# A decoder layer on one Trainium2 core: earlier weights, more store slots, and a value buffer inside x

## The chip, the cores and the metric

One core of a Trainium2 chip runs the whole program. Its engines are TensorE (PE in the rows; PEld is its weight load), VectorE (DVE), ScalarE (ACT), GpSimd (POOL) and SyncE (SP), each with an instruction queue of its own, and 16 DMA engines that serve all queues. The engines wait for one another by semaphores. The metric is the device time of one execution in microseconds (us).

## The reference

A batch of 4 sequences of 1024 tokens with 256 channels goes through one decoder layer, float32, layer norm behind each part:

```python
x = layernorm(x + attn(x))          # 16 heads of 16 channels, rotary positions, softmax over 1024 keys
x = layernorm(x + xattn(x, ctx))    # 16 heads of 64 channels over 77 context tokens of 192 channels
x = layernorm(x + ffn(x))           # 8-bit tokens, ternary weights, 1024 hidden channels, 3-tap convolution, silu

# attn
qkv = x @ qkv_w.T + qkv_b
q, k = rotary(q), rotary(k)         # x * cos + swapped(x) * sin, swapped: channel pairs exchanged
out = softmax(q k^T * 0.25) v  @ proj_w.T + proj_b
# xattn: softmax((x Wq)(ctx Wk)^T / 8) (ctx Wv) Wo + bo
# ffn: weight w -> clip(round(w * s), -1, 1) / s with s = 1 / mean(|w|)
```

Queries and keys of the self-attention are kept as three bfloat16 parts whose sum is the float32 value. For the cross-attention the kernel forms the products Wq (ctx Wk)^T and (ctx Wv) Wo once for each batch element, so that tokens meet only these.

## The kernel before, in words

The program has three stages, each a block that all engines enter and leave together: `attention_inputs`, `self_attention`, `token_layers`. Inside a block the order on each engine is that of the code, and every transfer is on the queue of the engine that issues it: SP's or GpSimd's.

**attention_inputs.** First a loop over 16 tiles (4 batch elements x 4 tiles of 128 channels: two of queries, two of keys; all 1024 tokens). For a tile TensorE forms the projection and a fourth of the values. ScalarE adds the bias (`plain`). GpSimd issues two transfers that write `plain` with its channels exchanged to `swapped` (2 x 256 KB). VectorE multiplies by the tables cos and sin (they lie in the tile `x`), adds (`rot`) and forms with ScalarE the three parts; `third_part` is its last operation on a tile. ScalarE copies the values to one of two buffers `v_ext` (`take_values`), and SP stores them as `v_rows` (272 KB) and the parts as `parts` (3 x 256 KB). From tile 6 to 11 SP also reads back pieces of queries and keys of the first head group into `q0` and `k0` (4 x 64 KB a tile). Between the swapped rows of two tiles GpSimd issues the loads of later inputs (`later_inputs(n)`); after the last tile it loads the second head group, 24 pieces of 64 KB, into `num` and `inv`.

Then 32 steps in which TensorE forms a pair of score blocks whose maxima VectorE takes (`max_pair`, `take_max`; after 16 of them `turn_rows`, whose result SP stores into `q0`, `store_max_rows`), and between them the cross-attention: 8 steps of keys and values, 8 steps of **query products** (two each; ScalarE copies them to a store slot `qk_out`, SP stores a slot as `cross_qk`, 616 KB) and 16 steps of **value products** (two each; slot `vo_out`, stored as `cross_rows` every second step, 616 KB from 77 partitions). A slot is filled again when its store has landed.

**self_attention.** 16 head groups, one after another: scores, exponentials, products with the values `v[gl % 2]`. The values of a group are loaded while the group before runs; the first ones at the head of the stage. In the last batch element `prepare_projection(gl)` loads what the token layers begin with, x among it; GpSimd adds `proj_b` to x, VectorE multiplies `num` by `inv`, the reciprocal sums. SP's program for a group ends with `store_sums` of its second half, then `prepare_projection`.

**token_layers.** Output projections, cross-attention and the feed-forward part for one batch element after another.

## Time and profile before

| | us |
|---|---|
| time, median of 3 runs (1647.43 to 1648.62) | 1647.64 |
| time of the profiled execution | 1647.76 |
| its span, first to last instruction | 1646.0 |
| TensorE busy in it | 1328.9 (81%) |
| VectorE busy | 1323.1 (80%) |
| ScalarE busy | 900.6 (55%) |
| GpSimd busy | 422.3 (26%) |

Busy times are of the whole span; the stages differ. attention_inputs ends at 213 us, self_attention at 930. All times of rows below are from the start of the span.

### The profile page before, as it was taken

How to read it: one execution, taken by the hardware profiler on the slowest of the kernel's cores; microseconds unless marked ns; L12 is line 12 of the kernel's file. 1: busy time of each engine (PE TensorE's matmuls, PEld its weight loads, DVE VectorE, ACT ScalarE, POOL GpSimd, SP SyncE). 2: the span in 40 equal slices, each digit the busy share in tenths (PEclk: the TensorE clock that was granted, in tenths of full speed). 3: DMA queues.
4: the chain of work that ended last, by engine and by line, in shares of the span. 5: the costliest groups of instructions: out<-in, count | busy, mean ns of one | idle time of the engine just before them, and what ended most of it. 6: DMA issues, size and time to landing. Idle time of an engine off the chain costs nothing. (4 is left out here: it accounts for less than half of the span.)

```text
span 1646.0 us, 22477 instructions
## 1 busy us (share of the span) xinstructions
PE 1328.9 (81%) x6745; PEld 595.1 (36%) x6758; DVE 1323.1 (80%) x2185; ACT 900.6 (55%) x1004; POOL 422.3 (26%) x415
## 2 busy tenths in 40 slices
PE   8847679998999989999899778877777777786632
PEld 4424212221222222222222346655554455554411
DVE  5976579997999979999997357689778986878566
ACT  3453457775777757777678412366225722772270
POOL 2350000000000000000100244265646555547246
PEclk9978879999999999999999989998899889888756
DMA  5994532111122222222102220400030000000000
GB/s 200 378 324 144 170 100 66 49 51 41 39 53 51 53 55 53 53 52 52 48 20 59 88 61 1 139 1 0 31 108 26 0 31 31 26 1 0 26 0 25
DMA packets 94657, 111.41 MB, mean 68 GB/s; under 512 B 33448, under 2 KB 72360, under 8 KB 94024
## 3 DMA queue, kind: packets, MB, share of 16 engines
q1 hardware_dynamic: 88872, 91.42, 18.6%
q0 software_dynamic: 5664, 18.53, 3.3%
q8 instruction: 58, 0.95, 0.2%
q14 instruction: 63, 0.52, 0.1%
HBM read 65.20 MB, written 36.04 MB: 62 GB/s over the span
## 5 line engine op out<-in xcount | busy, mean ns | idle before, releaser
L871 DVE TENSOR_REDUCE halves<-self_for_max 128x1 f32<-128x512 f32 x960 | 614.7, 685 | 27.8 <-PE self_for_max L787 21.1
L929 ACT ACTIVATE self_probs<-self_scores 128x1024 f32<-128x1024 f32 x512 | 496.1, 1021 | 204.6 <-PE self_scores L803 204.5
L823 PE MATMUL self_acc<-self_probs,self_v 128*32 128x512 f32 x2048 | 280.5, 613 | 2.1 <-issue 1.5
L1174 PE MATMUL tok_y_ps<-tok_vo,tok_pT 128*128 128x256 f32 (+1 forms) x640 | 161.7, 412 | 30.7 <-DVE tok_rp L1448 28.8
L856 POOL TENSOR_TENSOR x<-x,proj_b 128x2048 f32<-128x2048 f32 x1 | 4.5, 4517 | 595.0 <-DMA x<-in_x 595.0
L1174 PEld LDWEIGHTS tok_y_ps<-tok_vo,tok_pT 128*128 128x128 f32 (+1 forms) x640 | 132.5, 210 | 63.2 <-DVE tok_rp L1448 26.2
L1130 PE MATMUL tok_s_ps<-tok_qk,tok_rT 128*128 128x462 f32 (+1 forms) x384 | 142.9, 523 | 5.4 <-DVE tok_e L1472 3.3
L803 PE MATMUL self_scores<-self_q,self_k 112*128 112x512 bf16 x512 | 134.0, 382 | 1.3 <-DMA self_q<-self_max_rows_t 0.7
L1290 ACT COPY tok_pT<-tok_t_ps 128x512 f32<-128x512 f32 (+1 forms) x96 | 46.4, 514 | 147.6 <-PE tok_t_ps L1159 146.7
L1159 PE MATMUL tok_t_ps<-ident,tok_e 128*128 128x128 f32 x320 | 56.5, 319 | 84.4 <-POOL tok_e L1376 56.2
L787 PE MATMUL self_for_max<-self_k,self_q 48*128 48x512 bf16 x512 | 100.0, 387 | 13.2 <-DVE halves L871 13.2
L1382 POOL TENSOR_TENSOR tok_cv<-tok_side,tok_cv 128x1024 f32<-128x1024 f32 x32 | 79.6, 2487 | 93.0 <-ACT tok_side L1301 92.8
L1130 PEld LDWEIGHTS tok_s_ps<-tok_qk,tok_rT 128*128 128x128 f32 x384 | 73.9, 194 | 67.5 <-issue 59.8
L1376 POOL TENSOR_TENSOR tok_e<-tok_e,tok_csum 128x1232 f32<-128x1232 f32 x32 | 78.4, 2449 | 62.9 <-DVE tok_csum L1482 62.9
L787 PEld LDWEIGHTS self_for_max<-self_k,self_q 48*128 48x128 bf16 x512 | 24.5, 92 | 176.9 <-DVE halves L871 173.5
L1410 POOL TENSOR_TENSOR tok_g<-tok_g,tok_rows 128x2048 f32<-128x2048 f32 x16 | 74.4, 4671 | 16.6 <-ACT tok_rows L1316 16.6
L1159 PEld LDWEIGHTS tok_t_ps<-ident,tok_e 128*128 128x128 f32 x320 | 40.7, 160 | 103.0 <-issue 42.6
L803 PE MATMUL self_scores<-q,k 112*128 112x512 bf16 x256 | 70.0, 398 | 6.2 <-SPq L762 5.9
L1297 ACT ACTIVATE tok_cv<-tok_hs,conv_b,tok_taps_dq 128x1024 f32<-128x1024 f32 x32 | 39.5, 1235 | 55.8 <-DVE tok_hs L1516 55.5
L803 PE MATMUL self_scores<-num,inv 112*128 112x512 bf16 x256 | 67.2, 385 | 1.4 <-DMA num<-self_max_rows_t 1.4
L823 PEld LDWEIGHTS self_acc<-self_probs,self_v 128*32 128x32 f32 x2048 | 40.8, 108 | 68.2 <-issue 64.9
L803 PEld LDWEIGHTS self_scores<-self_q,self_k 112*128 112x128 bf16 x512 | 38.7, 98 | 71.4 <-issue 21.5
(173 smaller groups left out, 1928.0 us busy)
## 6 DMA issues: line engine op xcount, KB each, us to landing
parts<-qkv_part SPq DMA_DIRECT2D x48, 256.0 KB, 6.9
qkv_swapped<-qkv_plain POOLq DMA_DIRECT2D x32, 256.0 KB, 4.8
self_q<-parts SPq DMA_DIRECT2D x96, 64.0 KB, 2.7
self_k<-parts SPq DMA_DIRECT2D x96, 64.0 KB, 2.4
cross_qk<-qkv_part SPq DMA_DIRECT2D x8, 616.0 KB, 3.5
cross_rows<-qkv_swapped SPq DMA_DIRECT2D x8, 616.0 KB
tok_qk<-cross_qk SPq DMA_DIRECT2D x4, 1232.0 KB, 5.5
tok_vo<-cross_rows SPq DMA_DIRECT2D x4, 1152.0 KB, 8.4
```

The lines of the kernel that those rows point to most:

```text
L787: mm = nc.tensor.matmul(for_max[:, (MAXIMA * gl + 2 * n + odd) % 3], q[gl][rows, half, h, tile * P:(tile + 1) * P], k[gl][rows, h, keys * ...
L803: mm = nc.tensor.matmul(scores[:, pair, odd], k[gl][0:KT_ROWS, h, tile * P:(tile + 1) * P], q[gl][0:KT_ROWS, half, h], start=True, stop=True)
L823: mm = nc.tensor.matmul(acc[VW * h:VW * (h + 1)], value_columns(gl, tile, h), probs[:, step % 4, h], start=(tile == 0), stop=(tile == 7), ...
L871: nc.vector.tensor_reduce(halves[:, half, at, keys:keys + 1], for_max[:, (MAXIMA * gl + m) % 3], AX.X, ALU.max).then_inc(max_taken, 1)
L929: nc.scalar.activation(probs[:, step % 4, 2 * pair:2 * pair + 2], scores[:, pair], ACT.Exp, scale=float(D) ** -0.5).then_inc(exp_done, 1)
L1130: mm = nc.tensor.matmul(s_ps[:, j, 0:n], rT[:, c, k * P:(k + 1) * P], qk[:, c, BH * S * j:BH * S * j + n], start=(c == 0), stop=(c == CC - 1))
L1159: mm = nc.tensor.transpose(t_ps[:, chunk % 2, j % 4 * P:(j % 4 + 1) * P], e[:, k % 2, j * P:(j + 1) * P], ident[:])
L1174: mm = nc.tensor.matmul(y_ps[:], pT[rows, k % 2, j], vo[rows, j], start=(j == 0), stop=(j == JT - 1))
L1290: nc.scalar.copy(pT[:, k % 2, 4 * chunk:4 * chunk + n].rearrange("p j n -> p (j n)"), t_ps[:, chunk % 2, 0:n * P]).then_inc(s["pT_taken"], 1)
L1376: nc.gpsimd.tensor_tensor(heads, heads, csum[:, k % 2].unsqueeze(2).to_broadcast([P, H, S]), ALU.mult).then_inc(s["pn_done"], 1)
L1382: nc.gpsimd.tensor_tensor(cv[:, m % 2], side[:], cv[:, m % 2], ALU.add).then_inc(s["c2_done"], 1)
L1410: nc.gpsimd.tensor_tensor(g[part], g[part], rows[:, part[2]].unsqueeze(1).to_broadcast([P, FT // 2, HALF]), ALU.mult).then_inc(s["u_done"], 1)
```

## The change

Five edits. (1) The loads of the feed-forward weights, the context and the cross-attention's key and value weights are issued behind the swapped rows of tiles 0, 1 and 2; the projection's inputs behind tile 5; wqT behind tile 12. (2) The query products get three store slots, in the memory of `rot` and `rest`, for two in `part`; the value products four, in `swapped` and `plain`, for two in `swapped`. (3) SP stores the turned maxima behind the first store of value products. (4) The buffer `v[0]` of the self-attention is now the first part of the tile `x`; the first values are loaded into it in attention_inputs, when the tables are no longer needed, and x itself is loaded by `prepare_projection(3)`. GpSimd's addition and VectorE's product wait for all of the projection's inputs. (5) Some semaphores are merged.

```diff
+def value_slot(u):
+    return u["x"][:].rearrange("p k n -> p (k n)")[:, 0:V_SIZE]
...
-        rot = sb("rot", [P, 2, L])
-        rest = sb("rest", [P, 2, L])
+        rot_rest = sb("rot_rest", [P, 4, L])
+        rot, rest = rot_rest[:, 0:2], rot_rest[:, 2:4]
...
-        qk_out = of_parts[:, HC * KEYS:HC * KEYS + 2 * NB * QUAD].rearrange("p (s b n) -> p s b n", s=2, b=NB)
+        qk_out = rot_rest[:].rearrange("p m l -> p (m l)")[:, 0:QS * NB * QUAD].rearrange("p (s b n) -> p s b n", s=QS, b=NB)
...
-        vo_out = swapped[:].rearrange("p m l -> p (m l)").rearrange("p (s h n) -> p s h n", s=2, h=HC)
+        vo_out = [a.rearrange("p m l -> p (m l)").rearrange("p (s h n) -> p s h n", s=2, h=HC)[:, st]
+                  for a in (swapped[:], plain[:]) for st in range(2)]
...
+            sp.wait_ge(products_done, 2 * TILES)
+            for n in range(2):
+                sp.wait_ge(v_out[n], 16 * 2)
+            load_values(sp, t, value_slot(u), 0, 0, first_v_in)
             for st in range(2 * HG):
-                if st == ROWS_AT:
-
-                    sp.wait_ge(turned, 3)
-                    store_max_rows(sp, u["q0"], max_rows_t, 0, rows_out)
...
             for st in range(2 * NB):
                 b, first = st // 2, st % 2 * HC
+                if st == 1:
+
+                    sp.wait_ge(turned, 3)
+                    store_max_rows(sp, u["q0"], max_rows_t, 0, rows_out)
...
+                if n == 0:
+                    act.wait_ge(tile_done, TILES)
-                if c == 0 and st >= 2:
-                    act.wait_ge(qk_stored[st % 2], 16 * (st // 2))
+                if c == 0 and st >= QS:
+                    act.wait_ge(qk_stored[st % QS], 16 * (st // QS))
...
-                if n == 5:
+                if n == 0:
                     load(w_raw[:, 0].rearrange("p (c n) -> p c n", c=CC), by_chunk(t["w1T"]), ffn_in)
-                if n == 6:
+                if n == 1:
                     load(w_raw[:, 1].rearrange("p (c n) -> p c n", c=FT), by_chunk(t["w2T"]), ffn_in)
-                if n == 9:
+                if n == 2:
                     load(ctxT[:], by_chunk(t["ctxT"], CK), small_in)
                     load(wk[:], by_chunk(t["wk"], CK), small_in)
-                if n == 10:
                     load(wv[:], by_chunk(t["wv"], CK), small_in)
-                if n == 11:
+                if n == 5:
                     load(u["projT"][:], by_chunk(t["projT"]), projection_in)
...
-                if n == 14:
+                if n == 12:
                     load(wqT[:], by_chunk(t["wqT"]), products_in)
...
-        v = [sb(f"v{n}", [P, KT * HG * (D + 1) + VW - D - 1], F32) for n in range(2)]
+        v = [value_slot(u), sb("v1", [P, V_SIZE], F32)[:]]
...
-                                     (u["taps"][:], t["taps"]), (u["conv_b"][:], t["conv_b"]),
-                                     (u["x"][:], t["x"][0].rearrange("(k p) n -> p k n", p=P))):
+                                     (u["taps"][:], t["taps"]), (u["conv_b"][:], t["conv_b"])):
...
+                if gl == 3:
+
+                    sp.wait_ge(pv_done, 16 * (NG * NB - 1) + 4)
+                    sp.dma_start(u["x"][:], t["x"][0].rearrange("(k p) n -> p k n", p=P)).then_inc(projection_in, 16)
...
-            load_v(0, 0, True)
+            sp.sem_inc(v_in[0], 16)
...
-            pool.wait_ge(projection_in, 64)
+            pool.wait_ge(projection_in, 64 + HEADS_LOAD)
```

GpSimd's queue in the tile loop before, from the swapped rows of tile 3 (L510 and L511, two transfers a tile) on; up to there it holds nothing else (L473 is a load):

```order
L510 DMA qkv_swapped<-qkv_plain 64x1024
L511 DMA qkv_swapped<-qkv_plain 64x1024
L510 DMA qkv_swapped<-qkv_plain 64x1024
L511 DMA qkv_swapped<-qkv_plain 64x1024
L473 DMA num<-in_xT 128x2x1024
L510 DMA qkv_swapped<-qkv_plain 64x1024
L511 DMA qkv_swapped<-qkv_plain 64x1024
L473 DMA qkv_w_raw<-in_w1T 128x2x1024
```

And of the change, from tile 0 on (L532 and L533 are the two transfers of swapped rows, L496 a load):

```order
L532 DMA qkv_swapped<-qkv_plain 64x1024
L533 DMA qkv_swapped<-qkv_plain 64x1024
L496 DMA qkv_w_raw<-in_w1T 128x2x1024
L532 DMA qkv_swapped<-qkv_plain 64x1024
L533 DMA qkv_swapped<-qkv_plain 64x1024
L496 DMA qkv_w_raw<-in_w2T 128x8x256
L532 DMA qkv_swapped<-qkv_plain 64x1024
L533 DMA qkv_swapped<-qkv_plain 64x1024
L496 DMA qkv_ctxT<-in_ctxT 96x2x308
L496 DMA qkv_wk<-in_wk 96x2x1024
L496 DMA qkv_wv<-in_wv 96x2x1024
```

Five loads stand between the swapped rows of tiles 0 to 3, where there was none; before, the first of them, w1T, came behind tile 5, and the load of xT ahead of it.

SP's queue from the last tile's stores to the head of self-attention, before:

```order
L234 DMA parts<-qkv_part 128x1024 x3
L251 DMA cross_qk<-qkv_part 128x4x308 x5
L89 DMA q<-qkv_max_rows_t 2x16x32 x4
L251 DMA cross_qk<-qkv_part 128x4x308 x3
L257 DMA cross_rows<-qkv_swapped 77x8x256 x8
L114 UNCONDITIONAL_BRANCH
L690 UNCONDITIONAL_BRANCH
L707 DMA self_v<-v_rows 128x8x68
L77 DMA self_q<-parts 16x4x512
```

And of the change (L103 is the load of the first values):

```order
L248 DMA parts<-qkv_part 128x1024 x3
L103 DMA x<-v_rows 128x8x68
L265 DMA cross_qk<-qkv_rot_rest 128x4x308 x8
L275 DMA cross_rows<-qkv_swapped 77x8x256
L89 DMA q<-qkv_max_rows_t 2x16x32 x4
L275 DMA cross_rows<-qkv_swapped 77x8x256
L275 DMA cross_rows<-qkv_plain 77x8x256 x2
L275 DMA cross_rows<-qkv_swapped 77x8x256 x2
L275 DMA cross_rows<-qkv_plain 77x8x256 x2
L129 UNCONDITIONAL_BRANCH
L710 UNCONDITIONAL_BRANCH
L77 DMA self_q<-parts 16x4x512
```

The first values now come ahead of all stores of products, the eight stores of query products follow without a break, and the maxima (L89) stand between the first and the second store of value products.

SP's queue at the border from self-attention to the token layers, from the last two stores of sums on, before:

```order
L720 DMA attn<-self_sums 16x512
L722 DMA den<-self_sums 1x512
L630 UNCONDITIONAL_BRANCH
L1068 UNCONDITIONAL_BRANCH
L1097 DMA tok_sums<-den 128x128
L1080 DMA tok_qk<-cross_qk 128x2464
L1086 DMA tok_vo<-cross_rows 128x9x256
L1088 DMA tok_vo<-cross_rows 80x256
```

And of the change (L777 is the load of x):

```order
L737 DMA attn<-self_sums 16x512
L739 DMA den<-self_sums 1x512
L777 DMA x<-in_x 128x8x256
L651 UNCONDITIONAL_BRANCH
L1088 UNCONDITIONAL_BRANCH
L1117 DMA tok_sums<-den 128x128
L1100 DMA tok_qk<-cross_qk 128x2464
L1106 DMA tok_vo<-cross_rows 128x9x256
L1108 DMA tok_vo<-cross_rows 80x256
```

The load of x is the stage's last transfer; before, it was issued at the end of the last batch element's first group.

## Rows read from the trace of the kernel before

**Rows 1.** Windows, first stage: length, busy us of each engine, granted clock, DMA share, GB/s

```profile
25.00:30.00 5.00, 5.00 (x17) 2.88 (x17) 4.60 (x5) 1.90 (x3) 1.00 (x2) 1.00 0.27 105
...
40.00:60.00 20.00, 19.61 (x60) 10.90 (x58) 19.19 (x18) 10.59 (x13) 6.66 (x11) 1.00 1.02 383
...
80.00:100.00 20.00, 17.61 (x50) 10.71 (x51) 16.20 (x15) 14.79 (x18) 4.02 (x7) 0.91 1.02 342
...
100.00:120.00 20.00, 1.55 (x8) 1.02 (x6) 14.14 (x13) 7.80 (x9) 17.92 (x30) 0.66 1.01 304
```

**Rows 2.** Timeline of tile loop: start us, us, engine, line, tiles, idle before

```profile
33.42 1.22 DVE L550 TENSOR_TENSOR qkv_part<-qkv_rest,qkv_part 128x1024 bf16<-128x1024 f32 x1
...
39.29 1.22 DVE L550 TENSOR_TENSOR qkv_part<-qkv_rest,qkv_part 128x1024 bf16<-128x1024 f32 x1
...
117.55 0.58 ACT L410 COPY qkv_v_ext<-qkv_v_ps 128x512 f32<-128x512 f32 x1 [9.87 <-DMA v_rows<-qkv_v_ext]
...
130.04 0.56 PE L324 MATMUL qkv_v_ps<-qkv_abs_sum,qkv_ones 128*128 128x2 f32 x2 [28.48 <-ACT qkv_v_ext L410]
...
130.54 2.50 DVE L550 TENSOR_TENSOR qkv_part<-qkv_rest,qkv_part 128x1024 bf16<-128x1024 f32 x2
```

**Rows 3.** Waits of ScalarE, first 230 us: us in total, times, longest us

```profile
ACT qkv_v_ext L410 <- DMA v_rows<-qkv_v_ext: 37.5, 9, 9.9
```

**Rows 4.** DMA issues, 40 to 95 us: KB each, median us to landing

```profile
qkv_w_raw<-in_w1T POOLq DMA_DIRECT2D x1, 1024.0 KB, 10.3
```

**Rows 5.** Query products: timeline, then DMA view of 155 to 172 us, 40 slices

```profile
155.13 1.25 ACT L440 COPY qkv_part<-qkv_v_ps 128x616 f32<-128x616 f32 x2 [0.93 <-PE qkv_v_ps L350]
...
156.69 1.25 ACT L440 COPY qkv_part<-qkv_v_ps 128x616 f32<-128x616 f32 x2 [0.31 <-PE qkv_v_ps L350]
...
171.97 2.73 SPq L89 DMA_DIRECT2D q<-qkv_max_rows_t  x4
...
178.26 1.25 ACT L440 COPY qkv_part<-qkv_v_ps 128x616 f32<-128x616 f32 x2 [7.53 <-DMA cross_qk<-qkv_part]
...
GB/s 0 39 0 0 0 180 359 365 313 365 362 368 362 293 0 0 0 281 362 371 357 113 122 365 354 371 273 0 244 365 362 368 145 0 0 0 0 0 0 0
...
cross_qk<-qkv_part SPq DMA_DIRECT2D x5, 616.0 KB, 3.6
```

**Rows 6.** Value products: timeline, then DMA view of 183 to 214 us, 40 slices

```profile
180.17 0.58 ACT L449 COPY qkv_swapped<-qkv_v_ps 77x512 f32<-77x512 f32 x1 [0.66 <-PE qkv_v_ps L361]
...
182.31 0.58 ACT L449 COPY qkv_swapped<-qkv_v_ps 77x512 f32<-77x512 f32 x1 [0.70 <-PE qkv_v_ps L361]
...
195.47 1.06 ACT L449 COPY qkv_swapped<-qkv_v_ps 77x512 f32<-77x512 f32 x2 [0.28 <-PE qkv_v_ps L361]
...
196.81 1.06 ACT L449 COPY qkv_swapped<-qkv_v_ps 77x512 f32<-77x512 f32 x2 [0.28 <-PE qkv_v_ps L361]
...
213.39 0.17 POOL L850 MEMSET self_v<- 128x15 f32 x2 [93.56 <-POOLq L114]
...
GB/s 0 0 188 223 233 192 95 189 205 243 110 205 223 247 110 1 42 197 226 244 234 221 235 223 5 110 197 234 242 221 230 240 155 0 169 217 230 196 3 0
```

**Rows 7.** Into the token layers: one DMA issue, timeline, GpSimd multiplies of L1376

```profile
x<-in_x SPq DMA_DIRECT2D x1, 1024.0 KB, 5.7
...
812.18 4.52 POOL L856 TENSOR_TENSOR x<-x,proj_b 128x2048 f32<-128x2048 f32 x1 [595.00 <-DMA x<-in_x]
...
928.25 0.27 SPq L722 DMA_DIRECT2D den<-self_sums  x1
...
929.95 0.10 POOL L1359 MEMSET tok_minus_half<- 128x1 f32 x1 [113.25 <-POOLq L630]
...
962.05 2.23 DVE L1564 TENSOR_TENSOR num<-num,inv 128x2048 f32<-128x2048 f32 x1
...
962.21 4.16 POOL L1376 TENSOR_TENSOR tok_e<-tok_e,tok_csum 128x1232 f32<-128x1232 f32 x1 [13.51 <-DVE tok_csum L1482]
...
L1376 POOL TENSOR_TENSOR tok_e<-tok_e,tok_csum x32: 2245/2290/4172, 962.2 to 1517.6; 128x1232 f32<-128x1232 f32 x32
```

More of the change, by code:

```diff
@@ L264, in _ @@
                 sp.wait_ge(v_out[n], 16 * 2 * NB)
-                sp.wait_ge(qk_stored[n], 16 * HG)
-                sp.wait_ge(vo_stored[n], 16 * NB)
+            for n in range(QS):
+                sp.wait_ge(qk_stored[n], 16 * len(range(n, 2 * HG, QS)))
+            for n in range(VS):
+                sp.wait_ge(vo_stored[n], 16 * len(range(n, 2 * NB, VS)))
+            sp.wait_ge(first_v_in, 16)
         @block.tensor
```

74 lines of the change are left out of this document (36 added, 38 removed).

## The prediction

> **What bounds the kernel now.** I read the stretches of the first stage first. In the loop over tiles the 16 DMA engines have spare time early (a share of 0.27 at 25 to 30 us), and from 40 us on none: 1.02 at 40 to 60 us with 383 GB/s, 1.02 at 80 to 100 with 342, 1.01 at 100 to 120 with only 304 [rows 1]. Then the timeline of that loop. VectorE turns out one tile every 39.29 - 33.42 = 5.87 us. At that pace the pair of subtractions that ends the loop would start at 33.42 + 14 x 5.87 = 115.6, less three operations of 1.15 that the last tile does not have ahead of it, so at about 112; it starts at 130.54. The loop therefore loses 18.4 us. ScalarE shows why: its copy at 117.55 waited 9.87 us for a store of value rows, because there are two buffers for them and the store of two tiles earlier had not landed; over the stage these waits add up to 37.5 us [rows 2, 3]. TensorE's next phase starts at 130.04, released by such a copy [rows 2]. So this loop ends when the DMA queues let it.
>
> In the query products ScalarE takes two steps 1.56 us apart (155.13, 156.69) and then waits for stores: there are two slots. The last pair of copies, at 178.26, waited 7.53 us, since SP stood at its wait for the turned maxima, stored them at 171.97 and only then issued the stores behind them [rows 5]. In the value products the steps are 196.81 - 195.47 = 1.34 us where nothing holds them, and 2.13 us (180.17 to 182.31 for a step) at the beginning; the stage is over at 213.39 [rows 6]. Self-attention and the token layers, the other 1433 us, change in one place: their border [rows 7].
>
> **The weights in the tile loop.** Moved ahead of 36 us: w1T and w2T (1024 KB each), ctxT, wk and wv (231 + 768 + 768 KB), 3815 KB in all, five transfers on GpSimd's queue; the query weights wqT (1024 KB) move from tile 14 to tile 12, the five small loads from tile 11 to 5. No transfer is added, so no issue time is. The bytes leave the stretch whose engines are full and go to one at a share of 0.27. Each of them now stands in GpSimd's queue ahead of the swapped rows of the next tile, for which VectorE waits. Between two tiles' swapped rows there are about 5.87 - 1.4 = 4.5 us (512 KB at 383 GB/s take 1.4); w1T and w2T need 2.7 each, the three loads behind tile 2 need 4.7. I charge 1 us for the last.
>
> What remains to be moved at the end sets the new end. By VectorE's pace tile 10 is finished at 33.42 + 10 x 5.87 + 1.2 = 93.3. From there until TensorE can start its next phase (the value rows of tile 13 must have landed), SP's queue has the parts of tiles 10 to 12 (3 x 768 KB), the value rows of 11 to 13 (3 x 272) and two sets of query and key pieces (2 x 256): 3632 KB. GpSimd's queue has the last swapped rows (512), wo (1024) and 24 pieces of the next group (1536): 3072 KB. Together 6.86 MB; at the 304 GB/s of the last full stretch [rows 1] that is 22.6 us. A store lands 3.6 us after its issue, of which 616 KB at 365 GB/s are 1.73 [rows 5], so 1.9 more: 93.3 + 22.6 + 1.9 = 117.8, against 130.04. I take 12.2 - 1 = **11 us gained**. Bounds: at most 16 (the 18.4 less a landing that can't be hidden and half a microsecond for the copy); at least 5, if the old loss of 18 at the end shrinks only by wqT's share of what GpSimd had queued there (1024 of 3584 KB).
>
> **Slots and maxima.** With three slots the third pair needs no wait, and the pair of step 7 needs the store of step 4. The first store, issued at 156.4, lands at 160.0; the engines then move one per 1.73 us (616 KB at 365 GB/s), so store 4 lands at 160.0 + 4 x 1.73 = 166.9 and the last pair starts there instead of at 178.26: 11.3 us, 7.5 of which is SP's hold for the maxima. The steps can feed this, 1.56 being less than 1.73. ScalarE's new wait for the last tile costs nothing: that tile was finished 20 us earlier.
>
> The value products' first copy follows 180.17 - 178.26 = 1.9 later, now at 168.8. With four slots no copy waits; steps of 1.34. Their stores then set the end: they use 77 partitions and move at about 235 GB/s [rows 6], so 2.68 us each, just what two steps take. The first is issued after two steps and a copy, at 168.8 + 1.34 + 1.1 = 171.2; eight take 21.4; the last lands 1.9 later, at 194.5. The maxima's four issues, 2.73 us of SP, now stand between the first and second of them and are hidden but for about 0.4. With 0.3 to the next stage that is 195.2 against 213.39: **18 us gained** for both phases. Bounds: 14, if four steps still run at 2.13; 19.5, if the first phase also loses its half-speed transition.
>
> **The first values.** One load of 272 KB moves from the head of self-attention to a time when SP waits for nothing else and the engines are idle; before, it landed behind the first two steps of scores, and no wait of TensorE names it. I cost it at nothing both ways. Fewer semaphores and the renumbered counts: nothing.
>
> **The border.** The values' buffer is now x itself, so x can be loaded only after the last group but one, and SP's program puts that load behind the very last eight stores of sums. Before, GpSimd's addition began at 812.18, far ahead [rows 7]. Now: the last store is issued until 928.5; x lands 5.7 us later (1024 KB); GpSimd's addition takes 4.52 [rows 7]. VectorE's product of num and inv, which waited for fewer bytes before and was off the path, is released by the same count. Such a product (2.23 us, 962.05) once started 0.16 us ahead of a GpSimd multiplication that has a median of 2.29 us: that one took 4.16, so 1.9 more [rows 7]. The same is to be expected here: 5.7 + 4.5 + 1.9 = 12.1, in place of the 929.95 - 928.5 = 1.4 that the border took before: **10.7 us lost**. Nothing covers it: all engines leave the stage together, and the token layers' loads are behind it. Bounds: 8 (a load of 4.6 on empty engines, no blocking, 0.4 for the border) and 12.
>
> The Trainium skill, SBUF — State Buffer, section "SBUF: two separate sides", has this as a rule: VectorE and GpSimd share a port pair, and whoever starts first holds it for its whole instruction, a VectorE operation with two SBUF inputs too. The 4.16 us agrees. By the rule the border costs 10.7, by two independent engines 8.8.
>
> **Sum.** 11 + 18 - 10.7 = 18.3 us less. The profiled execution took 1647.76 us for its span of 1646.0 and lies 0.12 above the median shown, so 1647.76 - 18.3 = 1629.5.
>
> **Rivals.** (1) The jam at the end of the tile loop stays. The swap to earlier times leaves wo and the 24 pieces where they were, and a faster loop asks for its stores sooner. For it: 304 GB/s is the lowest full rate. Against: 3.9 MB and wqT are gone by then. The loop then gains 4 or 5: 4.5 + 18 - 10.7, 1636. (2) TensorE stays at the lower of its two clocks, 1.2 GHz, through the value products: 16 steps at 2.13 instead of 1.34 cost 12.6; 1642. A stretch in which it idles is granted less, 0.66 over 100 to 120 us [rows 1]. For it: the first steps there. Against: without the 7.5 us wait ahead of them there is nothing to lower it. (3) The other side: the early weights hold up the swapped rows. In the busy stretch w1T took 10.3 us to land [rows 4]. If swapped rows waited that long, tiles 1 and 2 would be late by 10.3 - 4.5 = 5.8 each and tile 3, with 1767 KB ahead, by 17.8 - 4.5 = 13.3; VectorE, the slowest engine there, never makes that up: 24.9 lost, 18.3 - 24.9 = -6.6, so 1654. It decides once the three add up to more than 18.3. Against it: the 10.3 was measured on full engines, and here they are at 0.27.
>
> The Trainium skill, DMA: Bandwidth & Descriptors, section "Queues, rings and completion order", bears on (3): on each engine a queue's descriptors are consumed in ring order, so what GpSimd issues later stands behind the weights. No row here shows an early load yet.
>
> **How the numbers follow.** Forecast 0.77, 1629.5, with 1622 to 1637 from its bounds; rival 1 0.12; rival 2 0.06; rival 3 0.03; 0.02 for losses that only cancel the gains. A measurement of this kernel tells about 0.2%, 3.3 us, from no change. Faster: 0.77 + 0.12 + 0.06 = 0.95, of which I give back 0.01; same 0.02; slower 0.04. All bounds at their low ends would be 5 + 14 - 12 = 7 us, 1641; at their high ends 16 + 19.5 - 8 = 27.5, 1620. The range is 1621 to 1641, which leaves out rivals 2 and 3.
>
> **What will show it.** TensorE's phase after the tiles should start at 116 to 120 instead of 130.04, and the DMA share at 40 to 80 us fall below 0.95. No copy of the query products should wait more than 2 us for a store, none of the value products at all, and self-attention should start near 184. The token layers should start 12 us after the last store of sums, with x's load, GpSimd's addition and VectorE's product in that gap. I am wrong if VectorE waits for swapped rows in tiles 1 to 3 for more than 2 us each, if the value rows' stores still hold ScalarE for 10 us near the loop's end, or if the gap at the border is filled by other work.

## The result and the profile after

The changed kernel takes 1642.03 us (median of 10, 1636.95 to 1644.52) where the kernel before takes 1650.01 (10 runs): 8.0 us apart by the medians. The ratio over all runs is 0.9942 (95% interval 0.9921 to 0.9964), which is 9.6 us less. The forecast was 18.3 us less, in a range of 1621 to 1641. The profiled execution spans 1640.7 us, 5.3 less than the one of before (1646.0). By place:

| from, to | before | after | moved | forecast |
|---|---|---|---|---|
| start to TensorE's phase after the tiles | 130.04 | 126.46 | -3.6 | -11 |
| to the first copy of query products | 25.1 | 25.9 | +0.8 | 0 |
| to the start of self-attention | 58.3 | 40.3 | -17.9 | -18 |
| to the end of SP's last store of sums | 715.1 | 717.0 | +1.9 | 0 |
| to the token layers | 1.4 | 12.5 | +11.1 | +10.7 |
| to the end | 716.0 | 718.5 | +2.5 | 0 |

The first line is where the forecast failed. Windows of the changed kernel, in the columns of [rows 1]:

```profile
25.00:30.00 5.00, 5.00 (x17) 2.91 (x16) 4.19 (x4) 1.90 (x3) 2.98 (x5) 1.00 0.93 326
...
40.00:60.00 20.00, 20.00 (x63) 11.74 (x62) 19.66 (x17) 11.88 (x14) 7.11 (x13) 1.00 0.93 353
...
80.00:100.00 20.00, 16.01 (x45) 9.04 (x43) 18.04 (x16) 12.98 (x16) 4.15 (x7) 0.91 1.02 329
...
100.00:120.00 20.00, 0.18 (x1) 0.00 (x0) 16.50 (x15) 8.01 (x10) 17.86 (x29) 0.62 1.04 309
```

At 25 to 30 us the DMA share has risen from 0.27 to 0.93: the early loads use what was free. But 40 to 60 are still at 0.93, and 80 to 120 as full as before. Timeline of the tile loop (start, length, engine, line, tiles, idle before and its releaser), against [rows 2]:

```profile
40.20 1.23 DVE L556 TENSOR_TENSOR qkv_swapped<-qkv_swapped,x 128x1024 f32<-128x1024 f32 x1 [3.70 <-DMA qkv_swapped<-qkv_plain]
...
83.31 0.93 POOL L496 DMA_DIRECT2D qkv_wqT<-in_wqT  x1
...
90.14 1.22 DVE L571 TENSOR_TENSOR qkv_part<-qkv_rot_rest,qkv_part 128x1024 bf16<-128x1024 f32 x1
...
92.28 0.59 ACT L431 COPY qkv_v_ext<-qkv_v_ps 128x512 f32<-128x512 f32 x1 [4.82 <-DMA v_rows<-qkv_v_ext]
...
97.89 1.22 DVE L571 TENSOR_TENSOR qkv_part<-qkv_rot_rest,qkv_part 128x1024 bf16<-128x1024 f32 x1
...
120.41 0.59 ACT L431 COPY qkv_v_ext<-qkv_v_ps 128x512 f32<-128x512 f32 x1 [4.97 <-DMA v_rows<-qkv_v_ext]
...
126.46 0.56 PE L345 MATMUL qkv_v_ps<-qkv_abs_sum,qkv_ones 128*128 128x2 f32 x2 [26.27 <-ACT qkv_v_ext L431]
```

VectorE waits 3.70 us for swapped rows at 40.20. They are those of tile 3, which it takes up before it finishes tile 1, so the last subtraction of tile 1 is late (9.60 after that of tile 0 instead of 5.80). From there it keeps 5.80 a tile until tile 9 (90.14); tile 10 comes 7.75 later (97.89). ScalarE still waits for value rows at 92.28 and 120.41. The view of ScalarE's waits [rows 3] has 19.9 us in 6 waits for 37.5 in 9:

```profile
ACT qkv_v_ext L431 <- DMA v_rows<-qkv_v_ext: 19.9, 6, 5.3
```

Timeline of the products, against [rows 5, 6]:

```profile
152.34 1.25 ACT L463 COPY qkv_rot_rest<-qkv_v_ps 128x616 f32<-128x616 f32 x2 [0.93 <-PE qkv_v_ps L371]
...
164.53 0.68 ACT L463 COPY qkv_rot_rest<-qkv_v_ps 128x616 f32<-128x616 f32 x1 [0.70 <-DMA cross_qk<-qkv_rot_rest]
...
165.97 0.58 ACT L472 COPY qkv_swapped<-qkv_v_ps 77x512 f32<-77x512 f32 x1 [0.18 <-PE qkv_v_ps L382]
...
168.90 0.73 SPq L89 DMA_DIRECT2D q<-qkv_max_rows_t  x1
...
186.08 0.58 ACT L472 COPY qkv_plain<-qkv_v_ps 77x512 f32<-77x512 f32 x1 [0.18 <-PE qkv_v_ps L382]
...
192.67 0.12 POOL L870 MEMSET x<- 128x15 f32 x1 [72.72 <-POOLq L129]
```

The last pair starts 12.19 us after the first, which was 23.13. Value copies step by 1.34 without a wait to the end, and the next stage starts 6.6 after the last one (GpSimd's memset at 192.67). Timeline of the border, against [rows 7]:

```profile
909.42 0.27 SPq L739 DMA_DIRECT2D den<-self_sums  x1
...
909.73 0.41 SPq L777 DMA_DIRECT2D x<-in_x  x1
...
915.04 2.29 DVE L935 TENSOR_TENSOR num<-num,inv 128x2048 f32<-128x2048 f32 x1 [40.72 <-DMA x<-in_x]
...
915.09 6.59 POOL L876 TENSOR_TENSOR x<-x,proj_b 128x2048 f32<-128x2048 f32 x1 [718.63 <-DMA x<-in_x]
...
922.20 0.10 POOL L1379 MEMSET tok_minus_half<- 128x1 f32 x1 [0.52 <-POOLq L651]
```

SP issues x 0.04 us after its last store; it lands 5.3 later, VectorE's product (2.29) and GpSimd's addition start together, and the addition takes 6.59 instead of 4.52.

### The profile page after: what moved, and what is told of

Its sections match the earlier page's. It is cut to its first block and busy times, and to the rows that moved or that the text cites. A ratio compares the mean times of both kernels' runs of the same rounds, so it can differ in the third digit from the quotient of the medians.

```text
span 1640.7 us, 22463 instructions
## 1 busy us (share of the span) xinstructions
PE 1334.5 (81%) x6745; PEld 596.8 (36%) x6758; DVE 1321.5 (81%) x2185; ACT 901.9 (55%) x1004; POOL 424.7 (26%) x415
## 5 line engine op out<-in xcount | busy, mean ns | idle before, releaser
L1194 PE MATMUL tok_y_ps<-tok_vo,tok_pT 128*128 128x256 f32 (+1 forms) x640 | 166.6, 421 | 30.4 <-DVE tok_rp L1468 28.5
L1194 PEld LDWEIGHTS tok_y_ps<-tok_vo,tok_pT 128*128 128x128 f32 (+1 forms) x640 | 136.0, 216 | 64.2 <-DVE tok_rp L1468 25.6
L843 PE MATMUL self_acc<-self_probs,x 128*32 128x512 f32 x1024 | 144.6, 623 | 1.1 <-issue 1.1
L843 PE MATMUL self_acc<-self_probs,self_v 128*32 128x512 f32 x1024 | 137.2, 608 | 0.6 <-ACT self_probs L949 0.6
L807 PEld LDWEIGHTS self_for_max<-self_k,self_q 48*128 48x128 bf16 x512 | 24.5, 92 | 178.1 <-DVE halves L891 174.7
```

The source lines that it names most:

```text
L807: mm = nc.tensor.matmul(for_max[:, (MAXIMA * gl + 2 * n + odd) % 3], q[gl][rows, half, h, tile * P:(tile + 1) * P], k[gl][rows, h, keys * ...
L843: mm = nc.tensor.matmul(acc[VW * h:VW * (h + 1)], value_columns(gl, tile, h), probs[:, step % 4, h], start=(tile == 0), stop=(tile == 7), ...
L1194: mm = nc.tensor.matmul(y_ps[:], pT[rows, k % 2, j], vo[rows, j], start=(j == 0), stop=(j == JT - 1))
```

## The experiments

All were made on the changed kernel. "Phase" is the start of TensorE's phase after the tiles, "self" that of self-attention, both in the one profiled execution; the ratio is to the kernel before, run beside it, whose median is the column "before". That column varies by 4 us, so medians of runs with different values in it are compared by their ratios (0.001 is 1.65 us). Where intervals overlap, a reading rests on the traces.

| run | phase | self | median us | before | ratio, interval |
|---|---|---|---|---|---|
| (changed kernel) | 126.46 | 192.67 | 1642.0 | 1650.0 | 0.9942 (0.9921 to 0.9964) |
| own_v | 127.54 | 193.60 | 1630.6 | 1648.4 | 0.9895 (0.9868 to 0.9922) |
| old_loads | 131.82 | 210.01 | 1644.8 | 1648.4 | 0.9980 (0.9958 to 1.0003) |
| maxima_early | 126.83 | 201.28 | 1649.9 | 1649.3 | 1.0003 (0.9986 to 1.0019) |
| two_slots | 127.77 | 204.13 | 1654.6 | 1649.3 | 1.0029 (1.0003 to 1.0056) |
| spread_ctx | 124.88 | 190.88 | 1645.4 | 1648.4 | 0.9998 (0.9960 to 1.0035) |
| late_pieces | 119.13 | 197.44 | 1635.8 | 1648.4 | 0.9922 (0.9886 to 0.9958) |
| late_weights | 120.69 | 187.11 | 1634.4 | 1651.7 | 0.9892 (0.9848 to 0.9935) |
| late_weights_spread | 114.47 | 181.15 | 1631.0 | 1647.7 | 0.9891 (0.9860 to 0.9922) |
| warm | 128.80 | 195.21 | 1636.5 | 1649.3 | 0.9907 (0.9872 to 0.9942) |
| own_late | 120.28 | 186.72 | 1623.3 | 1650.2 | 0.9862 (0.9816 to 0.9908) |
| own_late_warm | 124.04 | 190.00 | 1619.4 | 1649.3 | 0.9813 (0.9769 to 0.9856) |
| own_late_warm_old | 131.99 | 196.28 | 1625.2 | 1650.2 | 0.9846 (0.9831 to 0.9860) |
| own_late_warm_spread | 119.18 | 184.63 | 1615.5 | 1650.2 | 0.9791 (0.9777 to 0.9804) |
| all_late | 114.28 | 184.51 | 1613.8 | 1647.7 | 0.9783 (0.9754 to 0.9813) |

### One part undone

**own_v**: the border.

```diff
-        v = [value_slot(u), sb("v1", [P, V_SIZE], F32)[:]]
+        v = [sb(f"v{n}", [P, V_SIZE], F32)[:] for n in range(2)]
...
+                                     (u["x"][:], t["x"][0].rearrange("(k p) n -> p k n", p=P))):
```

> The changed kernel with the first group's values in a buffer of their own again: x is loaded in self-attention's last batch as before the change, the first values are loaded at the start of self-attention. Theory: what the shared slot saves is nothing, what it costs is the border between self-attention and the token layers (12.5 us in the changed kernel's trace from the last store of sums to the token layers, 1.4 before). So the border falls to 1 to 2 us and the time by 11, to about 1631. Self-attention itself lasted 717.0 us after and 715.1 before: if the values in x's slot are the cause, it is 715 here and the gain 13; if that was a difference between two executions, it stays anywhere between 715 and 717. Rival: the additions hide only because the last group is as long as it is, and the gain is under 5.

Timeline of own_v at the border:

```profile
908.74 0.27 SPq L734 DMA_DIRECT2D den<-self_sums  x1
...
910.43 0.10 POOL L1371 MEMSET tok_minus_half<- 128x1 f32 x1 [113.73 <-POOLq L646]
```

1.42 us instead of 12.5: the border is the price of the shared slot, as forecast. All nine profiles with the slot took 12.4 to 13.2 there, all six without it 1.4. The median is 11.4 below the changed kernel's; by the ratios it is 7.8, with intervals that just meet. Self-attention took 715.4. In eleven profiled executions without the matmuls added below it took 712.2 to 717.6, whichever buffer the values had, so the +1.9 of the table is the spread between executions.

**old_loads**: w1T, w2T, the context, wv, the small loads and wqT at tiles 5, 6, 9, 10, 11 and 14 again.

> The changed kernel with the weight loads at the tiles at which they were before (5, 6, 9, 10, 11, 14, 15). It takes the early loads out alone: TensorE's second phase (the line of the weight totals) should begin at about 130, 3.5 us later than in the changed kernel (126.46), and the time be 1645 to 1646. If part of the difference between the two profiled executions in the tile loop came from another cause, the slots for the cross products above all, it is under 1 us later. The wait of VectorE for tile 3's swapped rows (3.70 us) should be gone, and the waits of ScalarE for the value rows' stores back at 30 us or more in sum (19.9 in the changed kernel).

Timeline of old_loads:

```profile
118.14 0.58 ACT L431 COPY qkv_v_ext<-qkv_v_ps 128x512 f32<-128x512 f32 x1 [10.07 <-DMA v_rows<-qkv_v_ext]
...
131.82 0.34 PE L345 MATMUL qkv_v_ps<-qkv_abs_sum,qkv_ones 128*128 128x2 f32 x1 [29.51 <-ACT qkv_v_ext L431]
...
143.38 0.67 ACT L451 COPY qkv_plain<-qkv_v_ps 128x616 f32<-128x616 f32 x1 [4.22 <-PE qkv_v_ps L360]
...
148.33 0.67 ACT L451 COPY qkv_plain<-qkv_v_ps 128x616 f32<-128x616 f32 x1 [4.28 <-PE qkv_v_ps L360]
```

The phase starts 5.4 later than in the changed kernel, the value rows' waits are back (38.5 us in sum, VectorE's long wait is gone). It also shows something not expected: the key products step by 4.95 us, in the changed kernel by 2.59. TensorE's granted clock is 0.50, 1.2 GHz, from about 105 to 162 us here. Self-attention therefore starts 17.3 later in this profile, 5.4 by the phase and 11.9 by these steps, and only the first is the loads' price. The profiled execution, 1655.8, is the longest of the run's eleven.

**maxima_early**: the maxima stored ahead of the sixth query store again.

```diff
+                if st == 5:
+                    sp.wait_ge(turned, 3)
+                    store_max_rows(sp, u["q0"], max_rows_t, 0, rows_out)
```

> The changed kernel with the turned maxima stored ahead of the sixth query store again, as before the change; the slots stay at three and four. Theory: with three slots the hold itself no longer reaches ScalarE. The maxima are turned 13.0 us after the first query copy (165.31 against 152.34 in the changed kernel), so SP issues the sixth query store about 16 us after the first copy instead of 10; no later query copy needs that store, so the last pair still starts 12.2 after the first; but three query stores and the value stores then queue, the first value store moves on at about 173.5 instead of 168.5, and self-attention starts 3 to 5 us later, at 44 after the first query copy instead of 40.3. Rival, the forecast's own wording, in which 7.5 of the 11.3 us are the hold: the last pair starts 19 to 20 after the first, and self-attention starts 7 later.

Timeline of maxima_early, and below it the GB/s of its DMA view in 40 slices of 152 to 202 us:

```profile
164.85 1.25 ACT L463 COPY qkv_rot_rest<-qkv_v_ps 128x616 f32<-128x616 f32 x2 [0.37 <-DMA cross_qk<-qkv_rot_rest]
...
166.14 2.75 SPq L89 DMA_DIRECT2D q<-qkv_max_rows_t  x4
...
168.93 2.12 SPq L269 DMA_DIRECT2D cross_qk<-qkv_rot_rest  x3
```

```profile
GB/s 13 0 245 351 351 360 351 341 349 175 0 0 2 3 246 352 349 337 297 246 236 244 240 240 240 225 231 197 227 224 211 215 202 231 206 177 127 40 26 0
```

The last pair starts 12.15 after the first: with three slots the hold does not reach ScalarE, and the rival falls. The engines stand still for some 5 us while SP waits, and everything behind is late: self-attention starts 48.6 after the first copy instead of 40.3. The price, 8.3, is about twice the 3 to 5 that I expected; the value stores also run at 200 to 230 GB/s near the end.

**two_slots**: two slots for each kind.

```diff
-        QUAD, QS, VS = 4 * S, 3, 4
+        QUAD, QS, VS = 4 * S, 2, 2
```

> The changed kernel with two query slots and two value slots, as before the change; the maxima stay behind the first value store. Theory: a pair then waits for the store of two pairs earlier. Without the hold the kernel before went through seven pairs in 14.3 us (155.13 to 169.47), so the last pair starts about 16.7 after the first instead of 12.2; in the value products the copies wait about 1.6 at every second group, as before, but the stores, 2.68 each, set their end either way. Self-attention starts 5 to 6 later after the first query copy, 45.8 instead of 40.3. Rival: the slots bring everything and the place of the maxima nothing, so it is 58 as before the change.

Timeline of two_slots:

```profile
171.19 1.25 ACT L463 COPY qkv_rot_rest<-qkv_v_ps 128x616 f32<-128x616 f32 x2 [1.63 <-DMA cross_qk<-qkv_rot_rest]
...
190.19 1.07 ACT L472 COPY qkv_swapped<-qkv_v_ps 77x512 f32<-77x512 f32 x2 [1.62 <-DMA cross_rows<-qkv_swapped]
```

The last pair starts 17.1 after the first (16.7 expected) and the value copies wait 1.6 at every second group, four times. Self-attention starts 50.1 after the first copy: 9.8 later, more than the 5 to 6 that I expected: in its DMA view slices of 43 and 57 GB/s now stand between the value stores. 8.3 for the maxima's place and 9.8 for the slots are 18.1, the whole of the 17.9 (one profile each).

### The tile loop

**spread_ctx**: the early wait taken away.

```diff
-                if n == 2:
+                if n == 3:
                     load(ctxT[:], by_chunk(t["ctxT"], CK), small_in)
+                if n == 4:
                     load(wk[:], by_chunk(t["wk"], CK), small_in)
+                if n == 6:
                     load(wv[:], by_chunk(t["wv"], CK), small_in)
```

> The changed kernel with the context and its two weights loaded at tiles 3, 4 and 6 instead of all at tile 2, so that the swapped rows of tile 3 are not queued behind them. Theory 1, time lost early stays lost: the loop ran without a wait for six tiles after its 3.70 us at tile 3, so without that wait it ends about 3.5 us earlier, TensorE's second phase begins at 123, and the time is about 1638.5. Theory 2, the DMA engines set the end: they were busy 0.91 to 1.04 of each stretch of 20 us from 20 to 120, the bytes ahead of the loop's end are the same, so the 3.7 us come back as waits for stores at tiles 10 to 15, TensorE's second phase begins at 126 to 127, and the time stays at 1642.

The phase starts at 124.88, 1.6 to 2.9 earlier than in four executions of the changed loop (126.46, 126.83, 127.54, 127.77). The early wait was only partly away: VectorE now waits 2.20 at 50.95, and its last subtraction of tile 9 starts at 89.28, 0.9 to 2.4 earlier than in the four. So what it saved was kept to the phase, which is theory 1 with a smaller saving. The times do not show it: they run from 1636.9, the profiled one, to 1659.3, the ratio is 0.9998, and why five of the ten are above 1646 was not found.

**late_pieces**: the 24 loads of the next group's pieces held back.

```diff
+            pool.wait_ge(tile_done, TILES)
             load_qk(pool, t, q1, k1, 0, 1, next_in)
```

> The changed kernel with the 24 loads of the second group's query and key pieces (GpSimd, issued at 107.6 to 120 in the changed kernel) held back until VectorE has done the last tile. Theory 2, the DMA engines set the loop's end: 24 pieces, 1.6 MB at the 309 to 329 GB/s of the windows, are 4.8 us of all engines, so ScalarE's and VectorE's waits for stores at tiles 13 to 15 fall by about that, TensorE's second phase begins at about 122, and the time falls by 4 to 5, to 1637 to 1638, unless the pieces then hold up the stores of the query products. Theory 1, the early wait is what was lost: the loop ends as before, at 126 to 127, and the time stays at 1642.

The two queues in the DMA view of 128.5 to 137 us (packets, MB, share of 16 engines), where the pieces are nearly alone (GpSimd's queue is q0):

```profile
q0 software_dynamic: 531, 1.10, 89.3%
...
q1 hardware_dynamic: 637, 0.17, 13.8%
```

Timeline of the same run:

```profile
119.13 0.56 PE L345 MATMUL qkv_v_ps<-qkv_abs_sum,qkv_ones 128*128 128x2 f32 x2 [18.67 <-ACT qkv_v_ext L431]
...
125.80 0.67 ACT L451 COPY qkv_plain<-qkv_v_ps 128x616 f32<-128x616 f32 x1 [5.13 <-PE qkv_v_ps L360]
...
130.69 0.67 ACT L451 COPY qkv_plain<-qkv_v_ps 128x616 f32<-128x616 f32 x1 [4.22 <-PE qkv_v_ps L360]
```

The phase starts at 119.13, 7.3 to 8.6 earlier: the pieces did hold the loop's end. Nearly alone they moved 1.10 MB in 8.5 us with 89% of the engines, 145 GB/s of full engines. Beside other transfers they did better. The changed kernel's DMA view of 113 to 126.46 us, where GpSimd's queue holds the pieces alone, and below it that of late_pieces from tile 10's end to the last value rows, 99.4 to 117.2 us:

```profile
q0 software_dynamic: 694, 1.41, 43.3%
```

```profile
DMA packets 3322, 5.94 MB, mean 334 GB/s; under 512 B 408, under 2 KB 1526, under 8 KB 3320
```

1.41 MB in 13.46 us with 43.3% are 242 GB/s of full engines. Again the key products came at 1.2 GHz, 4.95 a step, and the profile lost what the loop had gained; the median is 6 below the changed kernel's, but the intervals of the ratios overlap.

**late_weights**: wqT and wo instead of the pieces.

```diff
-                if n == 12:
-                    load(wqT[:], by_chunk(t["wqT"]), products_in)
-                if n == 15:
-                    load(wo[:], by_chunk(t["wo"]), products_in)
...
             load_qk(pool, t, q1, k1, 0, 1, next_in)
+            pool.wait_ge(tile_done, TILES)
+            load(wqT[:], by_chunk(t["wqT"]), products_in)
+            load(wo[:], by_chunk(t["wo"]), products_in)
```

> The changed kernel with wqT and wo (1024 KB each, 128 partitions) loaded behind the 24 pieces once the last tile is done, instead of at tiles 12 and 15. The counterpart to late_pieces, which took 1536 KB in 24 loads out of the same stretch and moved TensorE's phase 7.3 to 8.6 earlier (119.1 against 126.5 to 127.8 in four executions). Theory 1, bytes alone set what a transfer costs there: 2048 KB cost 4/3 of the pieces, so the phase begins 9 or more earlier, at VectorE's own end of about 118.5. Theory 2, the pieces are dear for their bytes (alone on the engines they moved at about 134 GB/s in late_pieces, where the parts' stores reached 380): 2048 KB at 330 GB/s are 6.4, so the phase begins at 120.5 to 122. Rival to both: the wait at tile 10 and the end are the value stores' own rhythm, and the phase moves by less than 3. If wqT is what makes tile 10 late, VectorE's last subtraction of tile 10 starts at about 96 instead of 97.9.

Timeline of late_weights:

```profile
42.97 1.23 DVE L555 TENSOR_TENSOR qkv_swapped<-qkv_swapped,x 128x1024 f32<-128x1024 f32 x1 [5.31 <-DMA qkv_swapped<-qkv_plain]
...
98.70 1.22 DVE L570 TENSOR_TENSOR qkv_part<-qkv_rot_rest,qkv_part 128x1024 bf16<-128x1024 f32 x1
...
120.69 0.56 PE L345 MATMUL qkv_v_ps<-qkv_abs_sum,qkv_ones 128*128 128x2 f32 x2 [20.25 <-ACT qkv_v_ext L431]
```

From tile 1 on, VectorE keeps 5.80 a tile without a wait: tile 10's last subtraction at 98.70 is 9 x 5.80 after tile 1's at 46.51. So wqT made tile 10 late, unless the early wait of 5.31 had eased that place; the next run has no such wait and loses 0.5 at tile 10. The phase, 120.69, is in theory 2's range, but the early wait was 5.31 here, and with VectorE setting the end it does not tell the two theories apart.

**late_weights_spread**: and the early wait gone too (ctxT at tile 3, wk at 6, wv at 7).

> The run of the late weights (wqT and wo behind the last tile) with the context at tile 3 and its two weights at tiles 6 and 7 instead of all at tile 2. In late_weights VectorE lost 5.4 us at the swapped rows of tile 3 and kept its 5.80 us a tile from there to tile 13. Theory 1, what is lost early is lost for good when nothing holds the loop's end: TensorE's phase begins 3 to 5 earlier than there, at 116 to 118, and the time is about 1630. Theory 2, the engines' bytes set the end even so: the wait comes back at the stores of tiles 10 to 15, and the phase begins at 119.5 to 121.

Timeline of late_weights_spread:

```profile
92.28 1.22 DVE L572 TENSOR_TENSOR qkv_part<-qkv_rot_rest,qkv_part 128x1024 bf16<-128x1024 f32 x1
...
114.47 0.56 PE L345 MATMUL qkv_v_ps<-qkv_abs_sum,qkv_ones 128*128 128x2 f32 x2 [19.90 <-ACT qkv_v_ext L431]
```

The phase is at 114.47, 6.2 earlier than in late_weights (5.3 of wait and a start 1.2 earlier, less 0.5 at tile 10): theory 1. The forecast's 117.8 is reached once wqT and wo, which the change left near the loop's end, are out of it and the early wait is gone. Self-attention starts 6.0 earlier too, but the ratios, 0.9891 and 0.9892, do not show it: the gain rests on one profile of each run.

### The clock, and everything together

**warm**: work for TensorE in its idle 26 us.

```diff
+            pe.wait_ge(plain_done, TILES)
+            for at, count in ((TILES - 3, 8), (TILES - 2, 8), (TILES - 1, 4)):
+                pe.wait_ge(v_ext_done, at)
+                for one in range(count):
+                    nc.tensor.matmul(qk_ps[:, 0, one % 2], w[:, 0, 0:P], w[:, 0, 0:HALF], start=True, stop=True)
             weight_totals()
```

> The changed kernel with 20 added matmuls of TensorE (128 x 512, their result is never read) between the copies of value rows at the end of the tile loop, where it idles for 26.3 us. They add work and leave the result alone. Theory: the granted clock falls to 1.2 GHz in that gap and each execution gets it back at another time (at 134 us in the profiles of before and of the changed kernel, at 161 with the old loads, 149 with the late pieces, where the key and value products took 4.95 us a step instead of 2.59); this, not the loads, spreads the times. So here the clock stays at 2.4 GHz through the products, the first key copy comes 2 to 3 us earlier after the start of the phase, the time is 1638 to 1640, and no execution is over 1646. Rival: the clock falls all the same, since the added matmuls fill only half of the gap, and times and steps are those of the changed kernel.

The granted clock is 0.94 over 100 to 120 and 0.91 over 120 to 140 us (0.62 and 0.70 in the changed kernel), the first key copy comes 5.2 after the phase's start (6.2; I had expected 2 to 3 less), and the six executions lie within 1633.0 to 1639.7. But this profile's self-attention starts at 195.21, 2.5 later than the changed kernel's. Its gain is elsewhere: self-attention took 709.3 us. The last section returns to that.

**own_late_warm**, **own_late** and **own_late_warm_old** combine the edits of their names.

> Three edits together on the changed kernel: the first values in a buffer of their own (no load of x at the border), the 24 loads of pieces held back until the last tile is done, and the added matmuls, whose result is never read. If the three are independent: 11 from the border, 7.3 from the pieces (TensorE's second phase began at 119.1 instead of 126.5 there) and 2 from the clock, which must be at 2.4 GHz for the pieces' gain to survive: 20 less than the changed kernel, about 1622, and self-attention starts at about 183. If the clock stays low in the key and value products the pieces' gain is lost again, as in the profile of the late pieces (self-attention at 197.4): about 1634.

> The run of the three edits (own_late_warm) without the added matmuls: own buffer for the first values, pieces held back. It tells what the added matmuls bring. Theory: without them the clock's return is a matter of chance in each execution; with a late return the eight key and value steps take 4.95 instead of 2.59, up to 18 us, with an early one nothing is lost. So the executions spread over more than 8 us, the median is 1622 to 1632, and the first key copy comes 5 to 7 after the phase's start instead of 3.4. Rival: the added matmuls bring nothing that lasts (TensorE's phase began 4.9 later with them than without, at 124.0 against 119.1, and self-attention's own length varies by more than that), and the median is that of own_late_warm, 1619, or below.

> The run of the three edits with the weights loaded at the tiles at which they were before the change. In the changed kernel the early loads brought about 4 us (TensorE's phase began at 126.5 to 127.8 in four executions with them, at 130.0 and 131.8 in two without). Theory: what is left to move at the loop's end decides, so wv, the small loads and wqT, 2.1 MB more behind tile 10, cost 2.1 MB at 330 GB/s = 6.4 us less the 3.8 that the tile-3 wait costs the early loads: TensorE's phase begins 2.6 to 6.4 later than with the early loads, at 127 to 130, and the time is 1622 to 1626. Rival: once the 24 pieces are out of the loop's end, the place of the weights no longer matters, and phase and time are those of own_late_warm within 1.5.

own_late_warm gives 1619.4, a little better than the sum, but that is luck: its self-attention starts at 190.0 and not at 183, in part since VectorE waited 3.56 and 4.30 for the swapped rows of tiles 2 and 3, and the time came from a self-attention of 710.0 us where the changed kernel's took 717.0. Without the added matmuls, own_late: 1623.3, four executions within 1619.7 to 1626.3 and one at 1641.8. The intervals of the two ratios overlap, so what the added matmuls bring to the time is not shown.

With the weights where they were, own_late_warm_old: the phase 8 later and 1625.2. Its timeline shows that the added matmuls (L388) set this phase, and not the loads:

```profile
118.73 13.41 PE L388 MATMUL qkv_qk_ps<-wqkv 128*128 128x512 f32 x24 [8.07 <-ACT qkv_v_ext L431]
...
124.09 0.59 ACT L431 COPY qkv_v_ext<-qkv_v_ps 128x512 f32<-128x512 f32 x1 [0.15 <-DMA v_rows<-qkv_v_ext]
...
131.99 0.28 PE L340 MATMUL qkv_v_ps<-qkv_abs_sum,qkv_ones 128*128 128x2 f32 x2
```

ScalarE's last copy of value rows ends at 124.68, 1.6 later than in own_late_warm (123.11), but TensorE still has added matmuls to do until the phase. With overlapping ratios as well (0.9846 and 0.9813), what the early loads are worth once the pieces are away stays open, and the rival (their place no longer matters) is not refuted.

**own_late_warm_spread** and **all_late**.

> The run of the three edits with the context and its two weights at tiles 3, 4 and 6 instead of 2. With the pieces out of the loop's end, the loop should be nearly VectorE's own: 16 tiles of 5.80. Theory 1: then the wait of 3.7 to 4.1 for the swapped rows of tile 3 is lost for good, and without it TensorE's phase begins 2 to 3.5 earlier, at 120.5 to 122, and the time is 1616 to 1617. Theory 2: the wait comes back elsewhere, as it did in part in the changed kernel (spread_ctx began its phase at 124.9, 1.6 to 2.9 earlier than the four executions with the loads at tile 2): at 123 to 124, 1619.

> All edits together: own buffer for the first values, added matmuls whose result is never read, the context and its weights at tiles 3, 6 and 7, and wqT, the 24 pieces and wo, in this order, behind the last tile. The loop should be VectorE's own: 15 steps of 5.80 after the first tile at about 34, less the three operations that the last tile does not have, so TensorE's phase begins at 116 to 118, 1 to 3 earlier than in own_late_warm_spread (119.2), and the time is 1612 to 1615. Rival: wqT comes too late for the query products or the pieces hold up their stores; then the products begin later and the time is that of own_late_warm_spread or more.

own_late_warm_spread: phase at 119.18, 4.9 earlier than own_late_warm, of which 3.1 are VectorE's earlier first tile in this execution; 1615.5. The other 1.8 don't decide between the theories. all_late had the phase at 114.28, but its timeline shows the rival:

```profile
140.85 2.42 PE L366 MATMUL qkv_v_ps<-qkv_plain,qkv_wqT 64*128 64x308 f32 x8 [4.38 <-DMA qkv_wo<-in_wo]
...
142.29 0.68 ACT L463 COPY qkv_rot_rest<-qkv_v_ps 128x616 f32<-128x616 f32 x1 [5.65 <-PE qkv_v_ps L366]
```

TensorE waits 4.38 for wo behind the pieces, because its one wait ahead of the query products counts wqT and wo together. The query products begin at 142.29, as in own_late_warm_spread, and the two times don't differ. Both are 2.1 to 2.2% faster than the kernel before.

## Why the prediction was wrong

Two of its three terms held. **Slots and maxima**: 18 forecast, 17.9 measured; the last pair 12.2 after the first (11.8 forecast), value copies at 1.34 with no wait, as foretold. The split was off: the text gave 7.5 to SP's hold on ScalarE, but with three slots the hold doesn't reach ScalarE and works through the stores that queue behind it (8.3, maxima_early). That the total still fits so closely is partly luck. **The border**: 10.7 forecast, 11.1 measured. x took 5.3 to land (5.7) and the addition 6.59 (4.52 + 1.9 = 6.4).

The Trainium skill, SBUF — State Buffer, section "SBUF: two separate sides", has VectorE and GpSimd share a port pair that the first to start holds; the 6.59 us beside a product of 2.29 agrees.

**The tile loop** is the step that failed: 11 forecast, 3.6 measured. The text had the phase start at 117.8 + 1 = 118.8; it started at 126.46, 7.7 later. Two numbers were wrong: the time at which VectorE finishes tile 10, and the bytes that were still to be moved then. Of the text's signs, the DMA share at 40 to 80 us did fall below 0.95 (0.93 and 0.91) and no value store held ScalarE for 10 us; tile 3's wait, the phase and self-attention's start (near 184 foretold) failed.

*"By VectorE's pace tile 10 is finished at 33.42 + 10 x 5.87 + 1.2 = 93.3."* Its last subtraction started at 97.89 instead of 92.1, 5.8 late. The first tile was 0.7 late. The wait for the swapped rows of tile 3, priced at 1, cost 3.8. Tile 10 lost 2.0 more (97.89 - 90.14 = 7.75 for 5.80), and the pace of 5.80 instead of 5.87 gave 0.7 back. I had counted 4.5 us of room between two tiles' swapped rows at 383 GB/s, and three loads of 4.7; but with the loads of w1T and w2T the engines were no longer free before them (0.93 over 25 to 30 us; no run moved these two alone). The 2.0 at tile 10 came from wqT, which the change moved to tile 12; GpSimd issues it at 83.31, into full engines (a DMA share of 1.02), which the value rows' stores on SP's queue share with it. The text charged this move nothing. late_weights and late_weights_spread show both: without wqT at tile 12 the loss there is 0 and 0.5, and the early loss stays to the end.

*"Together 6.86 MB; at the 304 GB/s of the last full stretch [rows 1] that is 22.6 us."* With the landing, 24.5 from tile 10's end; it took 27.4. The rate held and the bytes did not. The changed kernel's DMA view from tile 10's end, 99.11, to 124.56, 1.9 ahead of the phase (SP's queue is q1):

```profile
DMA packets 4237, 7.74 MB, mean 304 GB/s; under 512 B 783, under 2 KB 1963, under 8 KB 4235
...
q1 hardware_dynamic: 2916, 4.12, 52.2%
q0 software_dynamic: 1319, 3.61, 51.4%
```

304 GB/s again, but 7.74 MB: 0.88 MB more than 6.86, and that is 2.9 us. GpSimd's queue moved 3.61 MB where the text has 3072 KB (3.15 MB): two tiles' swapped rows were still to be moved, issued from 98.22 and 101.60 on, and the text counted one tile's. SP's moved 4.12 MB where it has 3632 KB (3.72 MB): tile 10's value rows, issued at 96.50, and tile 13's parts, issued at 117.92, were in the stretch too.

1.57 MB of these bytes are the 24 pieces, priced like any others (5.2 us). They are dear, but that was not the error of the sum, since the stretch of before from which the 304 was taken holds them as well. The loop without them moved at 334 GB/s, and its phase came 7.3 to 8.6 sooner.

The Trainium skill, SBUF — State Buffer, section "Door 1: The DMA port swizzle (why [64,N] ≈ [32,N])", says that DMA bandwidth depends on how many of SBUF's 16 ports the partitions of a transfer reach, four neighbouring partitions sharing a slot. A piece goes to 16 partitions; the 145 GB/s of late_pieces, where nearly nothing else moved, agree, though no run here measured one piece by itself.

5.8 - 1 + 2.9 = 7.7. So the jam at the loop's end stayed, as in rival 1, at 0.12 (wqT, wo and the 24 pieces hold it, by late_weights_spread and late_pieces), and a small part of rival 3, the early wait, was real as well. Rival 1's loop gains 4.5, more than the 3.6, and the profiled pair adds +5.2 in three places that the change does not touch. Those are spread between executions: among the runs above with the same code there, the token layers took 715.6 to 718.7.

Rival 2, TensorE at 1.2 GHz, did not happen in the value products, but it is real one phase earlier: in two profiles, old_loads and late_pieces, key and value products take 4.95 a step, and what decides that is open.

## What to carry to other kernels

When a loop is held by DMA, list for each queue every transfer that is still to be moved in its last stretch, those issued just ahead of it included: here the stretch's mean rate came true and the list was 0.88 MB short. Don't price a group of transfers by the rate that it has alone (145 GB/s for the pieces) when it runs among others (242). Follow each moved load to the moment at which it is issued, since a load moved into a full stretch only chooses another victim. What VectorE lost early in this loop was lost for good: in the three pairs that differ in the early wait (spread_ctx, late_weights_spread, own_late_warm_spread) the phase kept what it had gained by tile 9 (0.9 to 2.4, 6.9 and 4.8 us; the phase 1.6 to 2.9, 6.2 and 4.9). A buffer shared over a stage border saves memory and puts a load, and what it releases, on the path.

## What the runs showed of the hardware

TensorE's clock after its idle stretch at the loop's end: in the profiles of before and after it is at 2.4 GHz again 4 and 5 us after the phase's start, but only about 30 us after it in old_loads and late_pieces. What decides this was not found; in the five profiles with the added matmuls the granted clock was low for at most 10 us at a time between 100 and 179 us (longest from 114 to 125 in own_late_warm_old).

With the added matmuls self-attention, 70 us later, was also shorter: five profiles with them took 708.8 to 710.5 us there, eleven without 712.2 to 717.6. Most of the difference to the changed kernel arises at the turns of the loop over batches, where profiles without them differ too (against the changed kernel old_loads loses 3.1 less at the first turn, warm 2.5 less). Timeline of the first turn, the changed kernel first, then warm:

```profile
379.34 0.61 PE L807 MATMUL self_for_max<-inv,num 48*128 48x512 bf16 x2 [4.58 <-issue]
...
385.91 1.02 ACT L949 ACTIVATE self_probs<-self_scores 128x1024 f32<-128x1024 f32 x1 [9.53 <-PE self_scores L823]
```

```profile
380.18 0.61 PE L812 MATMUL self_for_max<-inv,num 48*128 48x512 bf16 x2 [3.15 <-issue]
...
384.28 1.02 ACT L954 ACTIVATE self_probs<-self_scores 128x1024 f32<-128x1024 f32 x1 [5.62 <-PE self_scores L828]
```

TensorE waits there for nothing that the profile shows, 4.58 us and 3.15, and ScalarE gets its scores 3.9 us later in the one than in the other. Whether instructions added ahead of the loop change its turn, and how, was not tested and stays open.
